# Last cross attention of a four-layer decoder: rows and context in one buffer, one key product per chunk, the mask added on VectorE

## The chip, the cores and the metric

The kernel runs on one core of one Trainium2 chip. The metric is the device time of the whole program in microseconds (us). A core has TensorE (PE in the profile; PEld is its weight loads), VectorE (DVE), ScalarE (ACT), GpSimd (POOL) and the queue engine SP. TensorE writes its results into PSUM, in banks of 2 KB per partition.

## What is computed

The program is a decoder of four layers; each has a self attention, a cross attention and a feed-forward part. The change touches only the cross attention of the last layer. For each of 8 batches, with 256 rows of width 128, 64 context rows, and 16 heads of 64:

```python
xn = layer_norm(x, g1, b1)                 # x comes in normalized once already
cn = layer_norm(context, g2, b2)
q = xn @ Wq
k = concat([cn @ Wk, xn @ Wk])             # 64 context keys, then 256 row keys
v = concat([cn @ Wv, xn @ Wv])
sim = q @ k.T * 64 ** -0.5                 # per head
sim = where(context_mask, sim, -big)       # for the context keys
sim = where(key row > query row, -big, sim)  # causal for the row keys
x = x + softmax(sim) @ v @ Wo + bo
```

## The kernel before

The program runs stage after stage, with a barrier of all engines between them. The stage in question is `L3_xattn`, line 3076, with its class `L3_xattn_lane`, line 2753. Each engine has its own instruction program and works through it strictly in order; the engines meet at semaphores.

**Lanes.** Two lanes, one batch each, run side by side. `in_turn` interleaves them: at each `yield` an engine's program passes from lane A to lane B. The loop has 4 iterations of 2 batches. A lane has two PSUM banks in a ring (`T`) and a score buffer of two banks (`scores`, one bank per head of a pair). There is one score buffer per lane.

**Ahead of the loop** the stage loads the context (`raw`), normalizes it on VectorE, turns it on TensorE (line 3123) and scales it on ScalarE into `cnT` (line 3133). Only then does VectorE take the moments of the rows (`take_moments`, line 183) and normalize them (`norm_rows`, line 195), twice, since the rows are normalized a second time with `nrm2`. POOL computes the reciprocal roots (line 204) and clears `vc` (line 2814).

**Projections**, per batch: the turned rows go to `xnT` (line 2948); 8 query chunks (line 2850); 8 key chunks, each from two products, one of 64 context columns (line 2858) and one of 256 row columns (line 2859); the values (lines 2865 and 2872). float32 products appear twice in the trace, since each goes through TensorE in two passes.

**Score steps.** An iteration then makes 16 steps of each lane: 8 pairs of heads by 2 blocks of 128 query rows. Step i has keys 0 to 191 for the first block and 0 to 319 for the second (context first). In a step of one lane:

- TensorE waits for the exponentials of the lane's step before, makes the scores of both heads (line 2886), then adds the causal mask with a product of an identity and `tri` (line 2890) and the context mask with a product of ones and `hide` (line 2892), both in bfloat16. In a step for a first block it then makes the products of weights and values of an earlier head pair (`products`, lines 2937 and 2940). It ends with the transposes of the step two back (lines 2908 and 2916).
- VectorE copies out the result of those products (line 3033, first-block steps only), takes the negated maximum of the scores (line 3037), then the reciprocal of the sums (line 3044), and copies transposed weights (lines 2996 and 3054).
- ScalarE makes the exponentials of both heads (line 2980) and the copy of line 2985.
- POOL multiplies the weights by the reciprocals (lines 2826 and 2827).

## Time and profile before

| | |
|---|---|
| median of 3 runs | 2595.01 us (2594.4 to 2599.51) |
| the profiled execution's own time | 2594.86 us |
| its span | 2592.8 us, 42054 instructions |
| PE busy | 1981.7 us, 76% |
| DVE busy | 1602.2 us, 62% |
| ACT busy | 1050.5 us, 41% |
| POOL busy | 1001.7 us, 39% |

The span is the time between the first and the last instruction; the execution's own time is 2.1 us more. Busy shares are means over twelve stages with different limits, so they do not say what bounds this stage. The stage lies between 1998 us and 2449 us of the span: the time ahead of its loop, then four iterations of 108.2 us (the output products of line 2924 begin at 2116.82, 2225.04 and 2441.46 in the first, second and fourth). A view called timeline lists instructions in order of time, with runs of the same line merged; the difference of two starts on one engine is then the time that the work between them takes.

### The profile page before, as it was taken

To read this page: it belongs to the slowest core of one execution; us is meant where nothing else is said; L and a number is where in the kernel's file an instruction comes from. 1 tells how busy PE (TensorE), PEld (TensorE's weight loads), DVE (VectorE), ACT (ScalarE), POOL (GpSimd) and SP (SyncE) were. 2 spreads that over 40 slices of the span, in tenths; PEclk is the share of its full clock that TensorE was granted. 3 is DMA by queue.
4 is the path that set the end of the run, shared out by engine and by line. 5 is a ranking of instruction groups with operands and counts; after the bars stand their busy time and mean duration, and the time that the engine had idled before them with its cause. 6 is when DMAs were issued, how large, how long until landed. Compare 5 with 4: busy or idle time off the path is not lost. (4 is left out here: it accounts for less than half of the span.)

```text
span 2592.8 us, 42054 instructions
## 1 busy us (share of the span) xinstructions
PE 1981.7 (76%) x13138; PEld 1353.8 (52%) x13142; DVE 1602.2 (62%) x4365; ACT 1050.5 (41%) x2624; POOL 1001.7 (39%) x1370
## 2 busy tenths in 40 slices
PE   5996539999488835999996557576997999999832
PEld 2554327777375413566664234354564665656522
DVE  5765625555498887666667878776764455464610
ACT  2663314545243411744654344232243445454311
POOL 3550545666421102444454331122564234252422
PEclk7998669999799956999997679788898999999967
DMA  1004411111300000000000000000000000000121
GB/s 36 1 2 177 131 56 16 19 19 20 124 26 1 0 0 0 1 1 0 0 1 1 0 0 0 1 0 1 1 2 5 1 1 0 0 0 0 38 70 54
DMA packets 42259, 52.19 MB, mean 20 GB/s; under 512 B 3984, under 2 KB 37526, under 8 KB 41488
## 3 DMA queue, kind: packets, MB, share of 16 engines
q1 hardware_dynamic: 32288, 42.75, 5.0%
q0 software_dynamic: 7664, 6.75, 1.7%
q8 instruction: 70, 1.15, 0.2%
q10 hardware_dynamic: 2176, 1.05, 0.1%
q14 instruction: 61, 0.50, 0.1%
HBM read 37.95 MB, written 12.66 MB: 20 GB/s over the span
## 5 line engine op out<-in xcount | busy, mean ns | idle before, releaser
L2980 ACT ACTIVATE l3x_lane_p<-l3x_lane_s,l3x_lane_nmax 128x192 f32<-128x192 f32 (+1 forms) x256 | 118.8, 469 | 114.4 <-DVE l3x_lane_nmax L3037 114.4
L2826 POOL TENSOR_TENSOR l3x_lane_pc<-l3x_lane_p,l3x_lane_rec 128x128 f32<-128x128 f32 x128 | 51.1, 399 | 257.0 <-DVE l3x_lane_rec L3044 255.6
L337 POOL TENSOR_TENSOR l2a_lane_p<-l2a_lane_p,l2a_lane_weight 128x512 f32<-128x512 f32 (+1 forms) x128 | 105.8, 826 | 113.0 <-DVE l2a_lane_weight L673 109.7
L573 ACT ACTIVATE l2a_lane_p<-l2a_lane_r,l2a_lane_nmax 128x128 f32<-128x128 f32 (+1 forms) x256 | 106.0, 427 | 46.3 <-DVE l2a_lane_nmax L661 46.3
L435 PE MATMUL l2a_lane_r<-l2a_lane_kbd,l2a_lane_q 128*128 128x256 f32 (+1 forms) x256 | 110.6, 517 | 0.0
L1153 DVE TENSOR_REDUCE l0a_nmax<-l0a_first 128x2 f32<-128x512 f32 x128 | 82.4, 686 | 38.1 <-PE l0a_first L943 36.2
L2827 POOL TENSOR_TENSOR l3x_lane_p<-l3x_lane_p,l3x_lane_rec 128x512 f32<-128x512 f32 (+1 forms) x128 | 105.7, 826 | 0.0
L3037 DVE TENSOR_REDUCE l3x_lane_nmax<-l3x_lane_s 128x2 f32<-128x640 f32 (+1 forms) x128 | 87.8, 687 | 24.9 <-PE l3x_lane_s L2892 24.2
L2886 PE MATMUL l3x_lane_s<-l3x_lane_k,l3x_lane_q 64*128 64x320 f32 (+1 forms) x512 | 89.9, 428 | 8.7 <-ACT l3x_lane_p L2980 8.5
L943 PE MATMUL l0a_first<-l0a_km,l0a_q 32*128 32x512 f32 x256 | 92.2, 720 | 0.8 <-DVE l0a_nmax L1153 0.8
L4116 DVE TENSOR_TENSOR l0f_act<-l0f_a,l0f_rowv 128x256 f32 x39 | 16.6, 425 | 121.3 <-PE l0f_b L3786 121.3
L393 PE MATMUL l2a_lane_r<-l2a_lane_xnT,L_attn_weights 128*128 128x256 f32 x384 | 90.5, 390 | 0.0
L661 DVE TENSOR_REDUCE l2a_lane_nmax<-l2a_lane_r 128x2 f32<-128x512 f32 (+1 forms) x128 | 71.1, 555 | 29.3 <-PE l2a_lane_r L439 25.8
L1089 ACT ACTIVATE l0a_pt<-l0a_second 128x512 f32<-128x512 f32 x128 | 69.5, 595 | 47.1 <-PE l0a_second L963 47.0
L3663 POOL DMA_INDIRECT l0f_acc<-l0f_y,l0f_back_u x39 | 62.4, 1600 | 67.7 <-DVE l0f_back_u L4098 56.5
L963 PE MATMUL l0a_second<-l0a_qv,l0a_ka 32*128 32x256 f32 x512 | 82.0, 414 | 7.5 <-ACT l0a_pt L1089 7.5
L1153 DVE TENSOR_REDUCE l3a_nmax<-l3a_first 128x2 f32<-128x256 f32 (+1 forms) x128 | 65.4, 553 | 35.3 <-PE l3a_first L955 33.6
L1089 ACT ACTIVATE l3a_pt<-l3a_second 128x384 f32<-128x384 f32 x128 | 55.8, 488 | 62.6 <-PE l3a_second L963 62.6
L393 PEld LDWEIGHTS l2a_lane_r<-l2a_lane_xnT,L_attn_weights 128*128 128x128 f32 x384 | 70.4, 192 | 15.0 <-DVEq L597 5.5
L943 PE MATMUL l3a_first<-l3a_km,l3a_q 32*128 32x256 f32 (+1 forms) x256 | 76.4, 558 | 1.2 <-DVE l3a_nmax L1153 0.8
L2328 PE MATMUL l1a_y<-l1a_diag,l1a_state 128*128 128x128 f32 x512 | 66.7, 286 | 13.3 <-DVE l1a_state L2429 13.2
L3768 PE MATMUL l0f_a<-L_ffn_weights,l0f_hT 128*128 x312 | 75.8, 387 | 0.8 <-ACT l0f_hT L3909 0.8
(794 smaller groups left out, 6071.4 us busy)
## 6 DMA issues: line engine op xcount, KB each, us to landing
L_ffn_weights<-L_ffn SPq DMA_DIRECT2D x1, 13435.0 KB, 36.0
l3f_w<-L_ffn_W SPq DMA_DIRECT2D x16, 256.0 KB, 4.1
l0f_slots<-l0f_fill SPq DMA_DIRECT2D x1, 2574.0 KB, 13.1
l0f_xs<-l0f_slots SPq DMA_DIRECT2D x39, 66.0 KB, 1.8
L_attn_weights<-L_attn SPq DMA_DIRECT2D x1, 2449.0 KB, 11.0
L_xattn_weights<-L_xattn SPq DMA_DIRECT2D x1, 2114.0 KB, 18.8
L_ffn_weights<-L_ffn SPq DMA_DIRECT2D x16, 128.0 KB, 5.3
l0f_rowv<-L_ffn SPq DMA_DIRECT2D x1, 1024.0 KB, 7.2
```

Source lines behind the costliest of these rows:

```text
L337: pool.tensor_tensor(P[:, :, 0:n], P[:, :, 0:n], by[:, i % self.PR, :].unsqueeze(2).to_broadcast([128, 2, n]), ALU.mult).then_inc(self.p_d ...
L393: mm = pe.matmul(R.bank(k)[:, r * S:(r + 1) * S], w(key + "r" * r)[:, c * 128:c * 128 + 128], xnT[:, :], start=True, stop=True)
L435: mm = pe.matmul(so, self.q_sb[:, u * self.nq // self.NP, qt * 128:qt * 128 + 128], self.kbd[:, kh:kh + 2, 0:n], start=True, stop=not self ...
L573: e = act.activation(self.P[m][:, hh, 0:n], R.bank(k)[:, hh * S:hh * S + n], ACT.Exp, bias=self.nmax[:, m, hh:hh + 1], accum_out=self.sums ...
L943: mm = pe.matmul(so, q_sb[n // 2 % 2][32 * t:32 * t + 32, chunk(n % 2), 128 * qt:128 * qt + 128], km[n // 2 % 2][32 * t:32 * t + 32, :, n ...
L963: return pe.matmul(second[i % W][:, c0:c1], ka[m // 2 % 2][32 * t:32 * t + 32, v, m % 2, 128 * kt:128 * kt + 128], qv[m % 2][32 * t:32 * t ...
L1089: act.activation(PT[G % 4][:, t, 0:c1], second[i % W][:, 0:c1], ACT.Exp).then_inc(exped, 1)
L1153: v.tensor_reduce(nmax[n % 2][:, qt, r:r + 17:16], first[i % W][:, :].rearrange("p (v k) -> p v k", v=2)[:, :, 0:k], AX.X, ALU.max, negate ...
L2827: pool.tensor_tensor(P[:, :, SC:n], P[:, :, SC:n], by.to_broadcast([128, 2, n - SC]), ALU.mult).then_inc(self.p_done, 1)
L2886: pe.matmul(self.scores[:, j * 512:j * 512 + n], self.q_sb[lo:lo + 64, u, qt * 128:qt * 128 + 128], self.k_sb[lo:lo + 64, u, 0:n], start=T ...
L2980: e = act.activation(self.P[m][:, hh, 0:n], self.scores[:, hh * 512:hh * 512 + n], ACT.Exp, bias=self.nmax[:, m, hh:hh + 1], accum_out=sel ...
L3037: v.tensor_reduce(self.nmax[:, i % self.PR, :], self.scores[:, :].rearrange("p (j k) -> p j k", j=2)[:, :, 0:n], AX.X, ALU.max, negate=Tru ...
```

## The change

The buffer `xnT` becomes `xc`, 128 x 2 x 192: the first 128 rows, the 64 context columns, the other 128 rows, and 64 unused columns. Keys, scores and weights have the same order: rows 0 to 127, context, rows 128 to 255. A key chunk is now one product of 320 columns. A new table `fence` (bfloat16, per batch) holds `tri`, `hide`, `tri` in that order; of a step's keys the last 192 are the ones with a mask, for either block. The two mask products of TensorE go. Instead VectorE adds 192 columns of `fence` to both heads' scores in PSUM, in place, and waits for its own addition before it takes the maximum. VectorE also copies the context into `xc` for each batch. POOL's multiplications read and write the new order. Ahead of the loop the work on VectorE and POOL is put in another order, and POOL fills `fence`.

```diff
+    W = 128 + SC
-        self.xnT = st.sb("xnT", [128, S])
+        self.xc = st.sb("xc", [128, QT, self.W])
-        self.P = [st.sb(f"p{i}", [128, 2, K]) for i in range(self.PR)]
+        self.P = [st.sb(f"p{i}", [128, 2, QT, self.W]) for i in range(self.PR)]
+    def fenced(self, qt):
+        return slice(self.keys_of(qt) - self.W, self.keys_of(qt))
@@ pool @@
-                pool.tensor_tensor(self.Pc[m][:, :, :], P[:, :, 0:SC], by.to_broadcast([128, 2, SC]), ALU.mult)
-                pool.tensor_tensor(P[:, :, SC:n], P[:, :, SC:n], by.to_broadcast([128, 2, n - SC]),
-                                   ALU.mult).then_inc(self.p_done, 1)
+                pool.tensor_tensor(self.Pc[m][:, :, :], P[:, :, 0, 128:self.W], by.to_broadcast([128, 2, SC]), ALU.mult)
+                pool.tensor_tensor(P[:, :, 0:nb, 0:128], P[:, :, 0:nb, 0:128],
+                                   by.unsqueeze(3).to_broadcast([128, 2, nb, 128]), ALU.mult).then_inc(self.p_done, 1)
@@ tensor @@
+        pe.wait_ge(self.ctx_in, b + 1)
         for c in range(NP):
...
-            wk = w("k")[:, c * 128:c * 128 + 128]
-            pe.matmul(T.bank(k)[:, 0:SC], wk, self.cnT[:, c0, :], start=True, stop=True)
-            pe.matmul(T.bank(k)[:, SC:K], wk, xnT[:, :], start=True, stop=True).then_inc(T.full(k), 1)
+            pe.matmul(T.bank(k)[:, 0:K], w("k")[:, c * 128:c * 128 + 128],
+                      xc[:, :, :].rearrange("p t k -> p (t k)")[:, 0:K], start=True, stop=True).then_inc(T.full(k), 1)
...
-                              self.k_sb[lo:lo + 64, u, 0:n], start=True, stop=False, tile_position=(lo, 0))
-                for j in range(2):
-                    so = self.scores[:, j * 512:j * 512 + n]
-                    pe.matmul(so[:, n - 128:n], g["identb"][:, :], g["tri"][:, :], start=False, stop=False)
-                for j in range(2):
-                    mm = pe.matmul(self.scores[:, j * 512:j * 512 + SC], g["onesb"][:, :], g["hide"][:, c0, :],
-                                   start=False, stop=True)
+                                   self.k_sb[lo:lo + 64, u, 0:n], start=True, stop=True, tile_position=(lo, 0))
                 mm.then_inc(self.s_filled, 1)
@@ vector @@
+        v.tensor_copy(self.xc[:, 0, 128:self.W], self.cnT[:, c0, :]).then_inc(self.ctx_in, 1)
...
                 v.wait_ge(self.s_filled, b * NI + i + 1)
+                both = self.scores[:, :].rearrange("p (j k) -> p j k", j=2)[:, :, self.fenced(i % QT)]
+                v.tensor_tensor(both, both, self.fence[:, c0, self.fenced(i % QT)].unsqueeze(1)
+                                .to_broadcast([128, 2, self.W]), ALU.add).then_inc(self.s_fenced, 1)
+                v.wait_ge(self.s_fenced, b * NI + i + 1)
                 v.tensor_reduce(self.nmax[:, i % self.PR, :],
@@ L3_xattn, gpsimd @@
+            for ln in lanes:
+                ln.nrm.pool(pool, 0)
             pool.wait_ge(cstep, CT + 1)
             pool.tensor_tensor(crstd[:, :], cveps[:, :], chalf[:, :], ALU.pow).then_inc(cstep, 1)
             for ln in lanes:
-                ln.nrm.pool(pool, 0)
+                ln.nrm2.pool(pool, 0)
+            for k in (0, 128 + SC):
+                pool.tensor_copy(fence[:, :, k:k + 128], g["tri"][:, :].unsqueeze(1).to_broadcast([128, B, 128]))\
+                    .then_inc(fenced, 1)
+            pool.tensor_copy(fence[:, :, 128:128 + SC], g["hide"][:, :, :]).then_inc(fenced, 1)
             for ln in lanes:
-                ln.nrm2.pool(pool, 0)
+                pool.memset(ln.vc[:, :, :], 0.0).then_inc(ln.v_set, 1)
```

The order of the instructions moves at three places. The first is TensorE in a steady pair of steps: lane B's first-block step, then lane A's second-block step (`l3x_lane_s` the scores, `l3x_lane_t` the ring's banks). Before:

```order
L2886 MATMUL l3x_lane_s<-l3x_lane_k,l3x_lane_q 128x192 x2
L2890 MATMUL l3x_lane_s<-sb_tri,sb_identb 128x128 x2
L2892 MATMUL l3x_lane_s<-sb_hide,sb_onesb 128x64 x2
L2937 MATMUL l3x_lane_t<-l3x_lane_ptc,l3x_lane_vc 128x256
L2940 MATMUL l3x_lane_t<-l3x_lane_pt,l3x_lane_v 64x256
L2940 MATMUL l3x_lane_t<-l3x_lane_pt,l3x_lane_v 64x128
L2940 MATMUL l3x_lane_t<-l3x_lane_pt,l3x_lane_v 64x256
L2940 MATMUL l3x_lane_t<-l3x_lane_pt,l3x_lane_v 64x128
L2908 MATMUL l3x_lane_t<-sb_ident,l3x_lane_p 128x128 x2
L2916 MATMUL l3x_lane_t<-sb_ident,l3x_lane_pc 128x128
L2886 MATMUL l3x_lane_s<-l3x_lane_k,l3x_lane_q 128x320 x2
L2890 MATMUL l3x_lane_s<-sb_tri,sb_identb 128x128 x2
```

With the change, at the same place:

```order
L2892 MATMUL l3x_lane_s<-l3x_lane_k,l3x_lane_q 128x192 x2
L2937 MATMUL l3x_lane_t<-l3x_lane_ptc,l3x_lane_vc 128x256
L2940 MATMUL l3x_lane_t<-l3x_lane_pt,l3x_lane_v 64x256
L2940 MATMUL l3x_lane_t<-l3x_lane_pt,l3x_lane_v 64x128
L2940 MATMUL l3x_lane_t<-l3x_lane_pt,l3x_lane_v 64x256
L2940 MATMUL l3x_lane_t<-l3x_lane_pt,l3x_lane_v 64x128
L2908 MATMUL l3x_lane_t<-sb_ident,l3x_lane_p 128x128 x2
L2916 MATMUL l3x_lane_t<-sb_ident,l3x_lane_pc 128x128
L2892 MATMUL l3x_lane_s<-l3x_lane_k,l3x_lane_q 128x320 x2
```

The two mask products behind each score product are gone; nothing else on TensorE changes place. (Rows of register arithmetic are left out here and below.)

The second is VectorE in the same steps, both lanes' first-block steps (`l3x_lane_ot` the copied products, `nmax` the maxima, `rec` the reciprocals). Before:

```order
L3033 COPY l3x_lane_ot<-l3x_lane_t 128x256
L3037 TENSOR_REDUCE l3x_lane_nmax<-l3x_lane_s 128x2
L3044 RECIPROCAL l3x_lane_rec<-l3x_lane_sums 128x2
L2996 COPY l3x_lane_pt<-l3x_lane_t 128x2x128
L3054 COPY l3x_lane_ptc<-l3x_lane_t 128x128
L3033 COPY l3x_lane_ot<-l3x_lane_t 128x256
L3037 TENSOR_REDUCE l3x_lane_nmax<-l3x_lane_s 128x2
L3044 RECIPROCAL l3x_lane_rec<-l3x_lane_sums 128x2
```

With the change, as far as the next step of lane A:

```order
L3035 COPY l3x_lane_ot<-l3x_lane_t 128x256
L3040 TENSOR_TENSOR l3x_lane_s<-l3x_lane_s,l3x_fence 128x2x192
L3043 TENSOR_REDUCE l3x_lane_nmax<-l3x_lane_s 128x2
L3050 RECIPROCAL l3x_lane_rec<-l3x_lane_sums 128x2
L2997 COPY l3x_lane_pt<-l3x_lane_t 128x2x128
L3060 COPY l3x_lane_ptc<-l3x_lane_t 128x128
L3035 COPY l3x_lane_ot<-l3x_lane_t 128x256
L3040 TENSOR_TENSOR l3x_lane_s<-l3x_lane_s,l3x_fence 128x2x192
L3043 TENSOR_REDUCE l3x_lane_nmax<-l3x_lane_s 128x2
L3050 RECIPROCAL l3x_lane_rec<-l3x_lane_sums 128x2
L2997 COPY l3x_lane_pt<-l3x_lane_t 128x2x128
```

An addition stands ahead of each reduction and behind the copy of line 3035 (3033 before).

The third is VectorE ahead of the loop (`l3x_raw` the context, `l3x_lane_xn` the rows normalized once, `again` the second time). Before:

```order
L3144 BN_STATS l3x_cstats<-l3x_raw 128x6 x4
L3147 BN_AGGR l3x_cmv<-l3x_cstats 128x2 x4
L3149 TENSOR_SCALAR l3x_cveps<-l3x_cmv 128x4
L3152 TENSOR_SCALAR l3x_raw<-l3x_raw,l3x_cmv,l3x_crstd 128x128 x4
L183 BN_STATS l3x_lane_stats<-sb_x 128x6 x2
L187 BN_AGGR l3x_lane_mv<-l3x_lane_stats 128x2 x2
L189 TENSOR_SCALAR l3x_lane_veps<-l3x_lane_mv 128x2
L183 BN_STATS l3x_lane_stats<-sb_x 128x6 x2
L187 BN_AGGR l3x_lane_mv<-l3x_lane_stats 128x2 x2
L189 TENSOR_SCALAR l3x_lane_veps<-l3x_lane_mv 128x2
L195 TENSOR_SCALAR l3x_lane_xn<-sb_x,l3x_lane_mv,l3x_lane_rstd 128x128 x4
```

With the change, behind the first moments of the rows of both lanes (lines 183 to 189), which now come first:

```order
L3159 BN_STATS l3x_cstats<-l3x_raw 128x6 x4
L3162 BN_AGGR l3x_cmv<-l3x_cstats 128x2 x4
L3164 TENSOR_SCALAR l3x_cveps<-l3x_cmv 128x4
L195 TENSOR_SCALAR l3x_lane_xn<-sb_x,l3x_lane_mv,l3x_lane_rstd 128x128 x4
L183 BN_STATS l3x_lane_again_stats<-l3x_lane_xn 128x6 x2
L187 BN_AGGR l3x_lane_again_mv<-l3x_lane_again_stats 128x2 x2
L189 TENSOR_SCALAR l3x_lane_again_veps<-l3x_lane_again_mv 128x2
L183 BN_STATS l3x_lane_again_stats<-l3x_lane_xn 128x6 x2
L187 BN_AGGR l3x_lane_again_mv<-l3x_lane_again_stats 128x2 x2
L189 TENSOR_SCALAR l3x_lane_again_veps<-l3x_lane_again_mv 128x2
L3171 TENSOR_SCALAR l3x_raw<-l3x_raw,l3x_cmv,l3x_crstd 128x128 x4
L195 TENSOR_SCALAR l3x_lane_again_xn<-l3x_lane_xn,l3x_lane_again_mv,l3x_lane_again_rstd 128x128 x4
```

The rows' first moments now stand ahead of the context's, and the scaling of the context (line 3171) comes behind the first normalizing and the second moments of the rows.

## Rows read from the trace of the kernel before

**Rows 1.** Busy time by stretch: us, PE, PEld, DVE, ACT, POOL, PEclk, DMA share, GB/s.
```profile
2046.00:2116.80 70.80, 66.67 (x535) 40.46 (x532) 46.91 (x153) 39.84 (x144) 40.59 (x68) 1.00 0.00 1
...
1740.00:1750.00 10.00, 8.25 (x46) 5.04 (x46) 9.40 (x25) 8.43 (x16) 1.45 (x2) 1.00 0.00 0
```

**Rows 2.** TensorE's timeline, one pair of steps: start us, us, engine line op, count.
```profile
2090.14 0.60 PE L2886 MATMUL l3x_lane_s<-l3x_lane_k,l3x_lane_q 64*128 64x192 f32 x4
2090.67 0.29 PE L2890 MATMUL l3x_lane_s<-sb_tri,sb_identb 128*128 128x128 bf16 x2
...
2090.85 0.68 PE L2937 MATMUL l3x_lane_t<-l3x_lane_ptc,l3x_lane_vc 128*128 128x256 f32 x2
...
2094.87 0.44 PE L2908 MATMUL l3x_lane_t<-sb_ident,l3x_lane_p 128*128 128x128 f32 x2
...
2098.59 0.60 PE L2886 MATMUL l3x_lane_s<-l3x_lane_k,l3x_lane_q 64*128 64x192 f32 x4
```

**Rows 3.** VectorE's timeline in the same pair of steps.
```profile
2095.00 0.42 DVE L3033 COPY l3x_lane_ot<-l3x_lane_t 128x256 f32<-128x256 f32 x1 [1.12 <-PE l3x_lane_t L2940]
2095.34 0.55 DVE L3037 TENSOR_REDUCE l3x_lane_nmax<-l3x_lane_s 128x2 f32<-128x384 f32 x1
2095.80 0.15 DVE L3044 RECIPROCAL l3x_lane_rec<-l3x_lane_sums 128x2 f32<-128x2 f32 x1
...
2096.20 0.28 DVE L3054 COPY l3x_lane_ptc<-l3x_lane_t 128x128 f32<-128x128 f32 x1
...
2096.47 0.82 DVE L3037 TENSOR_REDUCE l3x_lane_nmax<-l3x_lane_s 128x2 f32<-128x640 f32 x1
```

**Rows 4.** ScalarE's timeline, the first exponential after that last reduction.
```profile
2097.41 0.53 ACT L2980 ACTIVATE l3x_lane_p<-l3x_lane_s,l3x_lane_nmax 128x320 f32<-128x320 f32 x1 [0.57 <-DVE l3x_lane_nmax L3037]
```

**Rows 5.** Groups by line and shape, VectorE: count, busy us, mean ns, idle before.
```profile
L3067 DVE TENSOR_TENSOR sb_x<-sb_x,l3x_lane_t 128x256 f32 x8 | 3.4, 421 | 22.5 <-PE l3x_lane_t L2924 22.5
...
L1614 DVE TENSOR_TENSOR l1x_lane_p<-l1x_lane_s,l1x_lane_top 128x512 f32<-128x512 f32 x32 | 21.1, 681 | 0.1
```

**Rows 6.** VectorE's timeline, last step of an iteration.
```profile
2105.91 0.48 DVE L183 BATCH_NORM_STATS2 l3x_lane_stats<-sb_x 128x6 f32 x2
...
2106.82 0.82 DVE L3037 TENSOR_REDUCE l3x_lane_nmax<-l3x_lane_s 128x2 f32<-128x640 f32 x1
```

**Rows 7.** TensorE's timeline, query and key products of the second iteration.
```profile
2125.10 7.17 PE L2850 MATMUL l3x_lane_t<-l3x_lane_xnT,L_xattn_weights 128*128 128x256 f32 x32 [0.44 <-ACT l3x_lane_xnT L2948]
2132.11 0.33 PE L2858 MATMUL l3x_lane_t<-l3x_cnT,L_xattn_weights 128*128 x2
...
2132.77 0.33 PE L2858 MATMUL l3x_lane_t<-l3x_cnT,L_xattn_weights 128*128 x2
```

**Rows 8.** Timeline of all engines ahead of the stage's loop.
```profile
2002.01 0.38 DVE L3147 BATCH_NORM_AGGREGATE l3x_cmv<-l3x_cstats 128x2 f32<-128x6 f32 x4
2002.42 0.17 DVE L3149 TENSOR_SCALAR l3x_cveps<-l3x_cmv 128x4 f32<-128x4 f32 x1
...
2003.81 1.11 DVE L3152 TENSOR_SCALAR l3x_raw<-l3x_raw,l3x_cmv,l3x_crstd 128x128 f32<-128x128 f32 x4 [1.21 <-POOL l3x_crstd L3110]
...
2006.26 0.78 ACT L3133 ACTIVATE l3x_cnT<-l3x_lane_s,L_xattn_weights 128x512 f32<-128x512 f32 x1 [10.65 <-PE l3x_lane_s L3123]
...
2009.84 0.60 DVE L195 TENSOR_SCALAR l3x_lane_xn<-sb_x,l3x_lane_mv,l3x_lane_rstd 128x128 f32<-128x128 f32 x2 [0.33 <-POOL l3x_lane_rstd L204]
2010.35 0.48 DVE L183 BATCH_NORM_STATS2 l3x_lane_again_stats<-l3x_lane_xn 128x6 f32<-128x128 f32 x2
...
2012.17 0.60 DVE L195 TENSOR_SCALAR l3x_lane_again_xn<-l3x_lane_xn,l3x_lane_again_mv,l3x_lane_again_rstd 128x128 f32<-128x128 f32 x2
...
2012.90 0.68 PE L2841 MATMUL l3x_lane_t<-sb_ident,l3x_lane_again_xn 128*128 128x128 f32 x2 [6.75 <-DVE l3x_lane_again_xn L195]
```

**Rows 9.** Groups by line and shape, POOL.
```profile
L2827 POOL TENSOR_TENSOR l3x_lane_p<-l3x_lane_p,l3x_lane_rec 128x512 f32<-128x512 f32 x64 | 66.5, 1039 | 0.0
...
L2814 POOL MEMSET l3x_lane_vc<- 128x1024 f32 x2 | 1.9, 951 | 0.1
```

More of the change, by code:

```diff
@@ L2769, with __init__ @@
     OUT = I0 + 4 * NP
-    def __init__(self, st, lane, lanes, g, w, cnT):
-        self.g, self.w, self.cnT = g, w, cnT
+    def __init__(self, st, lane, lanes, g, w, cnT, fence):
+        self.g, self.w, self.cnT, self.fence = g, w, cnT, fence
         NP, K = self.NP, self.K
@@ L2793, in __init__ @@
         self.rec = st.sb("rec", [128, self.PR, 2])
+        self.ctx_in = st.sem("ctx_in")
         self.ctx2_done, self.vc_half, self.v_set = st.sem("ctx2_done"), st.sem("vc_half"), st.sem("v_set")
+        self.s_fenced = st.sem("s_fenced")
         self.s_filled, self.max_done, self.exp_done = st.sem("s_filled"), st.sem("max_done"), st.sem("exp_done")
@@ L2813, in pool_setup @@
         self.nrm2.pool_setup(pool)
-        pool.memset(self.vc[:, :, :], 0.0).then_inc(self.v_set, 1)
     def pool(self, pool, b):
@@ L2850, in tensor @@
                 mm = pe.matmul(T.bank(k)[:, j * S:(j + 1) * S], w("q")[:, c * 128:c * 128 + 128],
-                               xnT[:, :], start=True, stop=True)
+                               xc[:, :, 0:128], start=True, stop=True)
             mm.then_inc(T.full(k), 1)
             yield
+        pe.wait_ge(self.ctx_in, b + 1)
         for c in range(NP):
@@ L2864, in tensor @@
             T.wait_free(pe, b, k)
-            pe.matmul(T.bank(k)[:, :], xnT[:, t * 128:t * 128 + 128], w("v")[:, hf * 512:hf * 512 + 512],
+            pe.matmul(T.bank(k)[:, :], xc[:, t, 0:128], w("v")[:, hf * 512:hf * 512 + 512],
                       start=True, stop=True).then_inc(T.full(k), 1)
@@ L2885, in tensor @@
                     lo = self.d * j
[L2886 to L2893 removed]
+                    mm = pe.matmul(self.scores[:, j * 512:j * 512 + n], self.q_sb[lo:lo + 64, u, qt * 128:qt * 128 + 128],
+                                   self.k_sb[lo:lo + 64, u, 0:n], start=True, stop=True, tile_position=(lo, 0))
                 mm.then_inc(self.s_filled, 1)
@@ L2947, in scalar @@
         T.wait_filled(act, b, self.XT)
-        act.activation(self.xnT[:, :], T.bank(self.XT)[:, 0:S], ACT.Identity, scale=w("g1"), bias=w("b1"))\
+        act.activation(self.xc[:, :, 0:128], T.bank(self.XT)[:, 0:S].rearrange("p (t q) -> p t q", t=QT), ACT.Identity,
+                       scale=w("g1"), bias=w("b1"))\
             .then_inc(T.free(self.XT), 1)
@@ L2979, in scalar @@
                 for hh in range(2):
-                    e = act.activation(self.P[m][:, hh, 0:n], self.scores[:, hh * 512:hh * 512 + n], ACT.Exp,
+                    e = act.activation(self.P[m][:, hh, :, :].rearrange("p t k -> p (t k)")[:, 0:n], self.scores[:, hh * 512:hh * 512 + n], ACT.Exp,
                                        bias=self.nmax[:, m, hh:hh + 1], accum_out=self.sums[:, m, hh:hh + 1])
@@ L3088, in L3_xattn @@
     cnT = st.sb("cnT", [128, B, SC])
+    fence = st.sb("fence", [128, B, L3_xattn_lane.K], BF16)
     raw_in, half_set = st.sem("raw_in"), st.sem("half_set")
+    fenced = st.sem("fenced")
     cstep, cfilled, cn_done = st.sem("cstep"), st.sem("cfilled"), st.sem("cn_done")
-    lanes = [L3_xattn_lane(st, n, LANES, g, w, cnT) for n in range(LANES)]
+    lanes = [L3_xattn_lane(st, n, LANES, g, w, cnT, fence) for n in range(LANES)]
     cps = lanes[0].scores
@@ L3140, in _ @@
             v.wait_ge(loaded, 16)
+            for ln in lanes:
+                ln.nrm.take_moments(v, 0)
             v.wait_ge(raw_in, 16)
@@ L3149, in _ @@
             v.tensor_scalar(cveps[:, :], cmv[:, :, 1], EPS, None, ALU.add).then_inc(cstep, 1)
+            for ln in lanes:
+                ln.nrm.norm_rows(v, 0)
+            for ln in lanes:
+                ln.nrm2.take_moments(v, 0)
             v.wait_ge(cstep, CT + 2)
@@ L3153, in _ @@
                     .then_inc(cstep, 1)
-            v.wait_ge(cn_done, 1)
+            for ln in lanes:
+                ln.nrm2.norm_rows(v, 0)
             for ln in lanes:
                 v.wait_ge(ln.v_set, 1)
-                ln.nrm.take_moments(v, 0)
-            for ln in lanes:
-                ln.nrm.norm_rows(v, 0)
-            for ln in lanes:
-                ln.nrm2.take_moments(v, 0)
-            for ln in lanes:
-                ln.nrm2.norm_rows(v, 0)
+            v.wait_ge(cn_done, 1)
+            v.wait_ge(fenced, 3)
             with v.Fori(0, B // LANES) as i:
```

7 lines of the change are left out of this document (3 added, 4 removed).

## Prediction

> **What bounds the kernel now.** The page's total says little, so I read three views of the stage in this order: busy time by stretch, the timeline of one pair of score steps engine by engine, and the waits in it. In the loop of the first iteration TensorE is busy for 66.67 of 70.80 us at full clock (1.00 is the upper of its two levels, 2.4 GHz), VectorE for 46.91 [rows 1]. TensorE is the bound, and not by far. One pair of steps of both lanes (a first-block and a second-block step each) runs from one score product of lane A to the next, 2090.14 to 2098.59: **8.45 us** [rows 2]. Eight such pairs and their ends make the 72 us of an iteration's steps.
>
> Behind TensorE a second chain is nearly as long. Each lane has one score buffer: scores, maximum, exponentials, next scores, one after the other. In a first-block step VectorE does not reach the maximum until it has copied out the products (it stands behind them in program order), so the two lanes hand each other along on VectorE. The last reduction of the piece starts at 2096.47, the exponential at 2097.41 and the next scores at 2098.59 [rows 2 to 4], with no slack in between. The reader should see that what is put on VectorE between copy and reduction has no cover of its own there.
>
> **Term 1, the mask.** TensorE loses 0.18 us per step and lane (2090.67 to 2090.85 [rows 2]); four of these leave it 8.45 - 4 x 0.18 = 7.73 us per pair. VectorE gains one addition of 2 x 192 elements per step and lane, and a wait for itself. The trace has no VectorE instruction that writes PSUM. Its additions out of PSUM take 0.421 us for 256 elements and 0.681 us for 512 [rows 5]; 384 lie half way, **0.55 us**, and these two are the ends of the range. An instruction that waits for its own engine's last one starts 0.03 us after its end (2002.01 + 0.38, then 2002.42 [rows 8]), while others start 0.08 us before it (2095.00 + 0.42, then 2095.34 [rows 3]). So an addition moves its reduction by 0.58 us.
>
> Now the chain, from lane A's first-block scores to its next ones:
> - 2090.14 to 2094.87 on TensorE (scores, products and transposes of A, scores and products of B), less two masks: 4.73 - 0.36 = 4.37; then 0.13 to the copy on VectorE [rows 2, 3]. Sum 4.50.
> - VectorE for lane B: copy 0.34, the new addition 0.58, reduction 0.46, reciprocal and copy 0.40, last copy 0.28 - 0.08 = 0.20 [rows 3]. Sum 6.48.
> - VectorE goes on with lane A's second-block step, whose scores have been ready meanwhile: the new addition 0.58, reduction to exponential 0.94, exponentials to next scores 1.18 [rows 2 to 4]. Sum **9.18 us**.
>
> Without the two additions this chain was 8.02 plus the two masks, 8.38, just under TensorE's 8.45. With them it is the bound: +0.73 us per pair. An iteration has seven such distances, 5.1 us. In its last step the two lanes' reductions stand in one line on VectorE with the moments of the next rows between them (2105.91, 2106.82 [rows 6]), so both additions are paid, less one mask: 1.16 - 0.18 = 1.0. That is 6.1 per iteration, and **+24.4 us** for four. Sixteen additions per iteration lie on the path, 64 in all: 0.13 more or less for one is 8.3 us.
>
> A rule speaks for more. The Trainium skill, page "Perfetto Trace Analysis", section "Optimizing Scalar/DVE Operations", gives a VectorE instruction about 60 ns of overhead on SBUF and about 125 ns on PSUM. No row here shows a result written to PSUM; by that page 0.065 more per addition would be 4.2 us more, an estimate that is no part of my sum.
>
> **Term 2, the keys.** A chunk takes 0.66 us now (2132.11 to 2132.77). The 32 query products of 256 columns take 7.01 us, 0.219 each [rows 7]. A product of 320 columns at that rate is 0.274, its two passes 0.55. That saves 0.11 per chunk; 8 chunks x 2 lanes x 4 iterations = 64 make **-7.0 us**. The copies that empty the banks are no bound (a lane fills a bank every second chunk). The other end is nothing saved, if the short products were hidden; I take the query rate, since it is the same engine with the same weights' shape.
>
> **Term 3, ahead of the loop.** Both lanes' first moments now fit into the wait for the context. Behind the small addition (2002.42, next start 0.09 later) come the first normalizing of two lanes, 2 x 0.51 (2009.84 to 2010.35), and their second moments, 1.82 (2010.35 to 2012.17). So the context's scaling starts at 2005.35 instead of 2003.81, and `cnT` is complete at 2006.26 + 0.78 + 1.54 = 2008.58 [rows 8]. TensorE's loop starts some 0.1 later instead of at 2012.90: **-4.2 us**. POOL now fills `fence`, 2560 columns, and clears `vc` last; VectorE's loop waits for both. By POOL's 1.04 us for 512 columns and 0.95 for a clearing [rows 9] that is 5.2 + 1.9 behind the second moments and their root, about 2006, so 2013. TensorE needs VectorE's new context copies only at the first key product, behind the queries' 7.0 us [rows 7], so after 2015.7. Costed at nothing; if POOL took 3 us more it would begin to show. POOL's multiplications with the new pattern cost nothing either: they end well ahead of their transposes.
>
> **Sum.** 2594.86 + 24.4 - 7.0 - 4.2 = 2608.1; the median of the runs is 2595.01, the same within 0.2. **Forecast 2608 us**, 13 slower. About 0.2% (5.2 us) is what a measurement here can tell from no change.
>
> **Rivals.**
> - *The addition is cheap (ends level, not slower).* If it costs what 256 elements cost and the reduction starts under its end as neighbours do, it moves the reduction by 0.42 - 0.08 = 0.34. Then 64 x 0.24 = 15.4 come off: 2592.7. It decides at 0.58 - 13/64 = 0.38 us per addition. For it: nothing but the absence of a row that writes PSUM. Against it: elements cost 1 ns each in the two rows, and the wait is in the code.
> - *TensorE stays the bound (faster).* Then the loop gains what TensorE loses: 0.72 x 8 x 4 = 23.0, and the time is 2594.9 - 23.0 - 11.2 = 2561. The Trainium skill, page "Perfetto Trace Analysis", section "Identifying the Most-Contended Engine", says to relieve the engine with the highest occupancy, and that is TensorE here, by rows 1. Against it stands the chain: 9.18 is 1.45 above 7.73, and the lanes would have to overlap on VectorE in a way that its program order forbids.
> - *TensorE's clock falls (slower still).* It would idle 1.4 us in 9.2. At an average of 0.85 its 4.37 in the chain grow by 0.77: 32 x 0.77 = 25, so 2633. Against it: in 1740 to 1750 it was busy for 8.25 of 10 us and kept 1.00 [rows 1], and the new loop has 8.4 of 10.
> - *The change does not take effect* is excluded by the order of the instructions.
>
> **Chances.** The forecast 0.70, all of it slower by over 0.2%. Cheap addition 0.19, of which 0.14 within 0.2% and 0.05 faster. TensorE bound 0.06, faster. Clock 0.05, slower. Faster 0.11, same 0.14, slower 0.75. The forecast's own range is 2600 to 2618 (8.3 either way, and the keys up to 7 less a gain, not both at once). For 8 in 10 it goes down into the cheap addition, to 2596, and up to 2621.
>
> **What would show it.** Right: additions of about 0.55 us with the reduction just behind; a pair of steps of 9.2 us; TensorE idle some 1.4 us per pair, waiting for the exponentials; additions on VectorE without idle time between lane B's copy and lane A's reduction; key chunks of 0.55; the loop's first transposes near 2008.7; clock 1.00. Wrong: an addition under 0.4 us, pairs that stay at 8.4 or below, a clock below 1.00 in the steps, or a first key product that waits for VectorE.

## The result, and the profile after

The change is **slower**: median 2615.61 us (5 runs, 2614.38 to 2626.15) against 2594.4 us of the kernel before (5 runs, 2588.61 to 2599.51). The ratio is 1.0093, 95% interval 1.0072 to 1.0114, so 19 to 30 us. The forecast was 2608, the range 2596 to 2621.

The profiled execution took 2614.38 us, its span is 2612.3. It understates the loss. Its stage began 7.39 us earlier than in the profile of before (POOL's first small clearing of the stage, `chalf`, at 1990.72, before at 1998.11), though nothing ahead of it is changed. In the profiles of this study it began anywhere from 1990.45 to 2001.95, and single runs of one kernel lie 10 us apart. So I measure the stage by itself, from that clearing to the start of the last output products: 443.35 us before (1998.11 to 2441.46), 470.03 after (1990.72 to 2460.75). **The stage grew by 26.7 us**, twice the forecast 13.2. A second profile of the change gave 470.05.

The steady loop first. The timeline of all engines, one pair of steps of the change:

```profile
2084.36 0.60 PE L2892 MATMUL l3x_lane_s<-l3x_lane_k,l3x_lane_q 64*128 64x192 f32 x4
...
2086.45 0.42 DVE L3035 COPY l3x_lane_ot<-l3x_lane_t 128x256 f32<-128x256 f32 x1 [0.36 <-PE l3x_lane_t L2940]
...
2086.79 0.56 DVE L3040 TENSOR_TENSOR l3x_lane_s<-l3x_lane_s,l3x_fence 128x384 f32<-128x384 f32 x1
...
2086.80 0.81 PE L2892 MATMUL l3x_lane_s<-l3x_lane_k,l3x_lane_q 64*128 64x320 f32 x4
...
2087.38 0.56 DVE L3043 TENSOR_REDUCE l3x_lane_nmax<-l3x_lane_s 128x2 f32<-128x384 f32 x1
...
2088.25 0.28 DVE L3060 COPY l3x_lane_ptc<-l3x_lane_t 128x128 f32<-128x128 f32 x1
...
2088.45 0.56 DVE L3040 TENSOR_TENSOR l3x_lane_s<-l3x_lane_s,l3x_fence 128x384 f32<-128x384 f32 x1
...
2088.94 0.81 PE L2892 MATMUL l3x_lane_s<-l3x_lane_k,l3x_lane_q 64*128 64x320 f32 x4 [0.63 <-ACT l3x_lane_p L2981]
2089.04 0.82 DVE L3043 TENSOR_REDUCE l3x_lane_nmax<-l3x_lane_s 128x2 f32<-128x640 f32 x1
...
2089.97 0.53 ACT L2981 ACTIVATE l3x_lane_p<-l3x_lane_s,l3x_lane_nmax 128x320 f32<-128x320 f32 x1 [1.09 <-DVE l3x_lane_nmax L3043]
...
2091.15 0.60 PE L2892 MATMUL l3x_lane_s<-l3x_lane_k,l3x_lane_q 64*128 64x192 f32 x4 [0.70 <-ACT l3x_lane_p L2981]
...
2093.62 0.60 PE L2892 MATMUL l3x_lane_s<-l3x_lane_k,l3x_lane_q 64*128 64x192 f32 x4
```

The chain of the prediction stands there. The copy at 2086.45, which waited for the products, is followed at once by the addition, the reduction, small copies, and the next addition at 2088.45; the reduction at 2089.04 releases the exponential at 2089.97, and that the scores at 2091.15. Nothing on VectorE waits in between. TensorE now idles 0.63 and 0.70 us per pair for the exponentials. A pair took 8.45 before [rows 2]; lane B's scores at 2084.36 and 2093.62 are **9.26** apart.

The addition and the reduction as groups of the page (count, busy us, mean ns, idle before), to be read beside [rows 5], and the waits of TensorE in the first iteration's steps:

```profile
L3043 DVE TENSOR_REDUCE l3x_lane_nmax<-l3x_lane_s 128x2 f32<-128x640 f32 (+1 forms) x128 | 88.4, 691 | 4.4
...
L3040 DVE TENSOR_TENSOR l3x_lane_s<-l3x_lane_s,l3x_fence 128x384 f32<-128x384 f32 x128 | 71.3, 557 | 11.1 <-PE l3x_lane_s L2892 10.5
```

```profile
PE l3x_lane_s L2892 <- ACT l3x_lane_p L2981: 12.0, 15, 2.4
PE l3x_lane_t L2937 <- ACT l3x_lane_pt L2986: 1.3, 1, 1.3
```

Busy time by stretch (columns as in [rows 1]; PEclk is the third number from the end). Before, every such stretch from 2020 to 2450 showed 1.00:

```profile
2030.00:2040.00 10.00, 5.61 (x29) 2.92 (x29) 8.00 (x19) 4.70 (x19) 2.45 (x6) 0.80 0.00 0
2040.00:2050.00 10.00, 9.76 (x57) 5.65 (x59) 7.59 (x21) 5.34 (x20) 5.59 (x9) 0.86 0.01 2
2070.00:2080.00 10.00, 8.23 (x54) 4.79 (x56) 7.91 (x23) 5.33 (x20) 5.47 (x9) 1.00 0.00 1
2100.00:2110.00 10.00, 7.79 (x47) 4.95 (x47) 8.44 (x33) 3.65 (x10) 5.94 (x10) 0.83 0.01 2
2150.00:2160.00 10.00, 8.27 (x34) 4.26 (x32) 7.90 (x20) 4.28 (x18) 4.86 (x9) 0.55 0.00 0
```

In the steady pairs the clock is whole. At the head and the tail of an iteration it is not. The head of the first iteration on TensorE shows what stood ahead of the fall:

```profile
2030.20 0.92 PE L2892 MATMUL l3x_lane_s<-l3x_lane_k,l3x_lane_q 64*128 64x192 f32 x8
2033.52 0.81 PE L2892 MATMUL l3x_lane_s<-l3x_lane_k,l3x_lane_q 64*128 64x320 f32 x4 [2.40 <-ACT l3x_lane_p L2981]
2034.59 0.81 PE L2892 MATMUL l3x_lane_s<-l3x_lane_k,l3x_lane_q 64*128 64x320 f32 x4 [0.26 <-ACT l3x_lane_p L2981]
2037.12 1.01 PE L2892 MATMUL l3x_lane_s<-l3x_lane_k,l3x_lane_q 64*128 64x192 f32 x4 [1.73 <-ACT l3x_lane_p L2981]
```

There are no products and transposes yet. TensorE waits 2.40, 0.26 and 1.73 us, and then four passes of 192 columns take 1.01 us instead of 0.60: the lower of the two levels, 1.2 GHz. Before, the first gaps there were 1.06 us each, and the clock stayed at 1.00:

```profile
2047.50 0.81 PE L2886 MATMUL l3x_lane_s<-l3x_lane_k,l3x_lane_q 64*128 64x320 f32 x4 [1.06 <-ACT l3x_lane_p L2980]
```

At the tail too the slow products start behind a gap that grew, 1.29 us at 2100.99 against 0.56 before (at 2107.61).

Ahead of the loop, the rows that answer to [rows 8, 9]:

```profile
1998.11 1.11 DVE L3171 TENSOR_SCALAR l3x_raw<-l3x_raw,l3x_cmv,l3x_crstd 128x128 f32<-128x128 f32 x4
...
1998.97 2.13 POOL L3124 COPY l3x_fence<-sb_tri 128x1024 bf16<-128x1024 bf16 x2
1999.13 3.57 DVE L195 TENSOR_SCALAR l3x_lane_again_xn<-l3x_lane_xn,l3x_lane_again_mv,l3x_lane_again_rstd 128x128 f32<-128x128 f32 x4
...
2001.05 0.61 POOL L3126 COPY l3x_fence<-sb_hide 128x512 bf16<-128x512 bf16 x1
2001.60 1.99 POOL L3128 MEMSET l3x_lane_vc<- 128x1024 f32 x2
...
2001.66 0.69 PE L2847 MATMUL l3x_lane_t<-sb_ident,l3x_lane_again_xn 128*128 128x128 f32 x2 [1.21 <-ACT l3x_cnT L3147]
...
2003.90 0.23 DVE L3004 COPY l3x_lane_ctx<-l3x_cnT 128x128 f32 x1 [1.20 <-POOL l3x_lane_vc L3128]
```

From the clearing of `chalf` to the first transposes it is now 10.94 us (1990.72 to 2001.66), before 14.79 (1998.11 to 2012.90).

**The stage in pieces**, us:

| | before | after | difference | forecast |
|---|---|---|---|---|
| `chalf` to first transposes | 14.79 | 10.94 | -3.85 | -4.2 |
| to the first scores | 31.87 | 28.54 | -3.33 | -1.75 |
| score steps, 4 iterations | 288.18 | 327.63 | +39.45 | +24.4 |
| 3 stretches between iterations' steps | 108.51 | 102.92 | -5.59 | -5.25 |
| sum | 443.35 | 470.03 | +26.68 | +13.2 |

The steps of the four iterations took 81.19, 81.83, 81.83 and 82.78 us, before 72.05 each. The error of the forecast is in that row.

### The profile page after: what moved, and what is told of

It reads as the page before. It is cut to its first block and busy times, and to the rows that moved or that the text cites. A ratio compares the mean times of both kernels' runs of the same rounds, so it can differ in the third digit from the quotient of the medians.

```text
span 2612.3 us, 40925 instructions
## 1 busy us (share of the span) xinstructions
PE 1968.5 (75%) x12502; PEld 1328.4 (51%) x12502; DVE 1673.0 (64%) x4501; ACT 1051.6 (40%) x2624; POOL 1004.5 (38%) x1373
## 3 DMA queue, kind: packets, MB, share of 16 engines
q8 instruction: 68, 1.11, 0.2%
## 5 line engine op out<-in xcount | busy, mean ns | idle before, releaser
L2892 PE MATMUL l3x_lane_s<-l3x_lane_k,l3x_lane_q 64*128 64x320 f32 (+1 forms) x512 | 97.4, 465 | 47.4 <-ACT l3x_lane_p L2981 47.4
L2892 PEld LDWEIGHTS l3x_lane_s<-l3x_lane_k,l3x_lane_q 64*128 64x128 f32 x512 | 42.4, 202 | 79.9 <-ACT l3x_lane_p L2981 66.8
L2328 PE MATMUL l1a_y<-l1a_diag,l1a_state 128*128 128x128 f32 x512 | 68.1, 290 | 13.8 <-DVE l1a_state L2429 13.8
L3040 DVE TENSOR_TENSOR l3x_lane_s<-l3x_lane_s,l3x_fence 128x384 f32<-128x384 f32 x128 | 71.3, 557 | 11.1 <-PE l3x_lane_s L2892 10.5
```

Of the source, the lines that this page charges most:

```text
L2892: mm = pe.matmul(self.scores[:, j * 512:j * 512 + n], self.q_sb[lo:lo + 64, u, qt * 128:qt * 128 + 128], self.k_sb[lo:lo + 64, u, 0:n], st ...
```

## The experiments

No run leaves work out; e4, e5 and e8 add some. "Stage" is the measure above; in the two kernels that were profiled twice it repeats to 0.02 and 0.05 us, while medians carry the 10 us between single runs, so I read the stage first.

**a0: the change once more.** No edit.

> The changed kernel as it is, for comparison on the same chip. From its first profile: 2615 us, a pair of score steps 9.26 us, the score steps of an iteration 81 us against 72 before, TensorE's clock below 1.00 in the first ten and the last ten us of the steps of each iteration.

Measured: median 2624.07 (6 runs), ratio 1.011 (1.009 to 1.0129), stage 470.05, steps 81.19 to 82.78 again. The stage repeats to 0.02 us, and the dips of the clock stand in the same places.

**e1: masks back on TensorE.** POOL's filling of `fence` and the wait for it go too; the rest of the change is kept.

```diff
+                at = n - 128 if qt else 0
+                for j in range(2):
+                    pe.matmul(self.scores[:, j * 512 + at:j * 512 + at + 128], g["identb"][:, :], g["tri"][:, :],
+                              start=False, stop=False)
+                for j in range(2):
+                    mm = pe.matmul(self.scores[:, j * 512 + 128:j * 512 + self.W], g["onesb"][:, :], g["hide"][:, c0, :],
+                                   start=False, stop=True)
...
-                v.tensor_tensor(both, both, self.fence[:, c0, self.fenced(i % QT)].unsqueeze(1)
-                                .to_broadcast([128, 2, self.W]), ALU.add).then_inc(self.s_fenced, 1)
-                v.wait_ge(self.s_fenced, b * NI + i + 1)
...
-            for k in (0, 128 + SC):
...
-            v.wait_ge(fenced, 3)
```

> One buffer, one key product per chunk and the new order ahead of the loop stay; the mask goes back to two TensorE products per head, and VectorE adds nothing. Theory (the addition on VectorE's chain is the whole loss, the other parts gain 7.0 and 4.2): pairs back at 8.45 us, clock 1.00 throughout the steps, 2594.4 - 11.2 = 2583 us. Rival (the new layout costs something itself, in POOL's or ScalarE's new patterns or in the setup): pairs longer than 8.45, 2594 us or more.

Measured: median 2580.6 (12 runs), ratio 0.9965 (0.9949 to 0.9981). Stage 433.24, steps 72.05, clock 1.00. The whole loss is the mask on VectorE: the steps, 39.45 us longer in the change, are back at their length before. Between the stages of e1 and the change lie 36.8 us only, because without the filling of `fence` e1 reaches its first transposes 12.88 us behind `chalf`, the change 10.94 (e10 shows what stands there), and takes 0.7 us more from there to the first scores. Keys and new order together are worth 10.1 us of stage.

**e3: the copy of the products behind the reduction instead of ahead of the addition.** VectorE's program order only.

```diff
-            j = i - LAG - 1
-            if j >= 0 and j % QT == QT - 1:
...
-                v.tensor_copy(self.OT[:, u, :], T.bank(k)[:, 0:S]).then_inc(T.free(k), 1)
             if i < NI:
...
                                 AX.X, ALU.max, negate=True).then_inc(self.max_done, 1)
+            j = i - LAG - 1
+            if j >= 0 and j % QT == QT - 1:
...
+                v.tensor_copy(self.OT[:, u, :], T.bank(k)[:, 0:S]).then_inc(T.free(k), 1)
```

> The changed kernel; on VectorE the copy of the products stands behind the maximum instead of ahead of the addition. Theory (the loss comes from the order on VectorE: the addition waits behind a copy that waits for TensorE's products): the chain of first-block steps loses the wait for the products, and the pair falls to about 8.4 us; 7 x 0.8 x 4 = 22 off, 2593 us. Rival (VectorE has too much work in all, wherever it stands): the pair stays at 9.2 us and the time at 2612 or more.

Measured: median 2599.75 (12 runs), ratio 1.0019 (1.0005 to 1.0033), stage 446.01: 24.0 us of the loss gone. VectorE's timeline in e3:

```profile
2083.09 0.56 DVE L3037 TENSOR_REDUCE l3x_lane_nmax<-l3x_lane_s 128x2 f32<-128x384 f32 x1
...
2083.94 0.42 DVE L3045 COPY l3x_lane_ot<-l3x_lane_t 128x256 f32<-128x256 f32 x1 [0.29 <-PE l3x_lane_t L2940]
...
2085.14 0.57 DVE L3034 TENSOR_TENSOR l3x_lane_s<-l3x_lane_s,l3x_fence 128x384 f32<-128x384 f32 x1
2085.74 0.82 DVE L3037 TENSOR_REDUCE l3x_lane_nmax<-l3x_lane_s 128x2 f32<-128x640 f32 x1
```

Addition and reduction no longer wait for the products that TensorE makes behind the scores; they run beside them, and the copy waits instead. The pair is 8.48 us, with the same 128 additions. The steps still take 75.6 to 76.5: the head stretch 2040 to 2050 showed clock 0.76.

**e4: seven extra products in the first two steps of each iteration** (lane B, query weights, result never read), to keep TensorE busy in its gaps.

```diff
+                fill = {0: 4, 1: 3}.get(i, 0) if self.awake else 0
+                for _ in range(fill):
+                    T.wait_free(pe, b, self.I0)
+                    pe.matmul(T.bank(self.I0)[:, 0:256], w("q")[:, 0:128], xc[:, :, 0:128], start=True, stop=True)
```

> The changed kernel with 7 more float32 products of 256 columns per iteration on TensorE, into a ring bank that nobody reads before it is written anew: 4 behind lane B's first scores, 3 behind its second, where TensorE idles 2.4 and 1.7 us. Theory (the clock falls after these idle times and costs some 2 to 3 us per iteration at the head of the steps): clock 1.00 there, 8 to 10 us faster than the change, 2606 us. Rival (the fallen clock is hidden behind VectorE, or does not follow from the idle time): within 3 us of the change, or slower by the added products.

Measured: median 2612.41 (6 runs), ratio 1.0073 (1.0056 to 1.0091), stage 459.81, that is 10.2 less than the change. Its stretches:

```profile
2030.00:2040.00 10.00, 8.38 (x47) 5.18 (x48) 8.41 (x20) 4.99 (x20) 3.13 (x6) 1.00 0.01 2
2040.00:2050.00 10.00, 9.08 (x61) 5.01 (x57) 7.95 (x24) 5.35 (x20) 5.22 (x10) 1.00 0.00 0
...
2100.00:2110.00 10.00, 8.40 (x63) 5.46 (x62) 9.43 (x38) 2.81 (x7) 5.91 (x9) 1.00 0.01 2
```

More work for TensorE, and the stage is shorter. The steps took 79.20, 79.99, 79.12 and 79.12; the 79.99 is the one iteration whose tail still dipped (0.83 from 2210 to 2220). So the additions alone cost 7.1 us per iteration at full clock, 28.4 in all, and **the clock costs 11.1** (327.63 less 79.20 and three times 79.12). The pair stays at 9.26: the clock had no part in that. Of the 11.1, 6.2 lie in the heads (first scores to lane A's seventh: 23.93 and three times 24.56 in the change, 22.85 in e4) and 4.9 in the tails (lane A's fifteenth scores to the output products: 20.24 to 21.20, against 19.33 and less). All four heads kept 1.00 with products in their gaps. The tails kept it in three iterations of four, though e4 adds nothing near them and has the same gap of 1.29 us there; why is not shown.

**e5: the addition twice.** The mask is added two times; what was masked stays masked.

```diff
+                for again in (1, 2):
                     v.tensor_tensor(both, both, self.fence[:, c0, self.fenced(i % QT)].unsqueeze(1)
                                     .to_broadcast([128, 2, self.W]), ALU.add).then_inc(self.s_fenced, 1)
-                v.wait_ge(self.s_fenced, b * NI + i + 1)
+                    v.wait_ge(self.s_fenced, 2 * (b * NI + i) + again)
```

> The addition of the mask is done twice in every step (the masked scores come out masked still; nothing else changes). Theory (the additions lie bare on the chain between copy and exponential): the steady pair grows by two additions with their waits, 2 x 0.59, from 9.26 to 10.44 us, and the time by 64 x 0.59 = 38 us, to 2650, and by up to 8 more for the head of each iteration, where the lanes have no products to hide anything, 2658 at most if TensorE's clock is no lower than in the change. Rival (an addition costs 0.34 on the path, as neighbours overlap): +22, 2634. Rival (half of the additions is hidden by other waits): +19, 2631.

Measured: median 2668.19 (4 runs), ratio 1.0279 (1.0252 to 1.0306), stage 514.43, 44.4 over the change. The pair grew by 1.35 to 10.61, not by 1.18:

```profile
2082.65 0.42 DVE L3035 COPY l3x_lane_ot<-l3x_lane_t 128x256 f32<-128x256 f32 x1 [0.96 <-PE l3x_lane_t L2940]
2082.99 1.16 DVE L3041 TENSOR_TENSOR l3x_lane_s<-l3x_lane_s,l3x_fence 128x384 f32<-128x384 f32 x2
2084.18 0.56 DVE L3044 TENSOR_REDUCE l3x_lane_nmax<-l3x_lane_s 128x2 f32<-128x384 f32 x1
...
2085.25 0.41 DVE L3035 COPY l3x_lane_ot<-l3x_lane_t 128x256 f32<-128x256 f32 x1
```

The copy at 2085.25 no longer waits (in the change it had waited 0.36). Lane A's first-block addition, which that wait covered, is on the chain now too: three additions of 0.59, less the 0.43 that lay between (1.50 from reduction to copy in the change, 1.07 here), is 1.34. No addition is cheap on this chain; both rivals fall.

**e6: e1 and e3 together** (masks on TensorE, copy behind).

> Masks on TensorE as in the kernel before, and VectorE copies the products out behind the reduction instead of ahead of it. Theory (without the additions TensorE is the bound and VectorE's order has slack): the pair stays at 8.45 us, clock 1.00, span as in e1, 2576, median within 0.2% of 2580. Rival (the order is worth something by itself, about what it gave with the additions in, 12 to 24 us): 2556 to 2568.

Measured: median 2583.2 (10 runs), ratio 0.9951 (0.9935 to 0.9966), stage 433.12 against e1's 433.24. The order on VectorE is worth 24 us with the additions and 0.1 without, which is no more than the spread.

**e8: e3 and e4 together** (copy behind, extra products).

> All masks on VectorE, copy behind the reduction, and seven extra products whose result nobody reads in the first steps of each iteration. Theory (in e3 the steady pair is back at 8.48 us, and what is left of its loss, 3.9 us per iteration, is the head at clock 0.76 to 0.90, 3.1, and the end): with the head's clock at 1.00 the first score product to the seventh of lane A takes 21 us instead of 23.2; 8 to 9 us off e3, span 2589, median 2590. Rival (the head is slow because the additions are bare there, whatever the clock): the clock is 1.00 and the head still takes over 22.5, span 2595 or more.

Measured: median 2596.76 (10 runs), ratio 1.0 (0.9978 to 1.0022), stage 440.41, 5.6 less than e3, clock 1.00 throughout. That falls between the two cases. The stretch from the first scores to lane A's seventh takes 22.09 us in the first iteration, in e3 23.16, before 20.04. So about a third of what e3 still lost there was the clock (over the four iterations 5.6 of 13.8 us), and the rest the additions of the first steps. That those are bare because there are no products for them to lie beside is read from the program and not tested by itself.

**e7: copy behind, and the masks shared.** VectorE adds them in first-block steps from step 4 on, TensorE makes the others (under `if not on_v` stand e1's mask products).

```diff
+    def on_vector(self, i):
+        return i >= 4 and i % QT == 0
@@ tensor @@
+                    on_v = self.on_vector(i)
-                                   self.k_sb[lo:lo + 64, u, 0:n], start=True, stop=True, tile_position=(lo, 0))
+                                   self.k_sb[lo:lo + 64, u, 0:n], start=True, stop=on_v, tile_position=(lo, 0))
+                if not on_v:
...
@@ vector @@
+                if self.on_vector(i):
...
```

> Copy behind the reduction, and the masks shared: VectorE adds them in the first-block steps from step 4 on, TensorE makes them in the second-block steps and in the first four. Theory (e3 left TensorE idle 0.64 us per pair behind the second-block reductions, and nowhere else): without the additions in those steps the chain on VectorE is short enough for TensorE to be the bound, with two masks in place of four per pair: 8.45 - 0.36 = 8.09 us. That is 0.36 x 6 = 2.2 per iteration off e1, clock 1.00 throughout, so span 2567 and about 9 us below e6. Rival (first-block additions are on the chain too, since the reduction of lane B stands ahead of lane A's): the pair stays at 8.4 to 8.5, span 2576. Rival (TensorE idles more and its clock falls): clock under 1.00 in the steps, span above 2576.

Measured: median 2578.77 (5 runs), ratio 0.9926 (0.9902 to 0.9951). Stage 423.40, steps 70.25 in each iteration, pair 8.15. This stretch is exactly one pair of e7:

```profile
2068.74:2076.89 8.15, 8.15 (x62) 4.81 (x61) 6.49 (x19) 4.85 (x19) 4.74 (x8) 1.00 0.00 1
```

TensorE is busy for all of it. The span, 2578.5, missed the expected 2567 because this execution began the stage at 2001.36, e1's at 1991.81; the stage is 9.8 shorter than e1's.

**e12: e7 again, more rounds.**

> e7 once more, more rounds, beside e9 to e11 on one chip. Theory: steps of an iteration 70.25 (pair 8.14, clock 1.00), the stage 5.6 us shorter than in e1, and about 17 us faster than before, ratio 0.993 or 0.994. Rival (e7's lead over e6 was the spread of the runs): ratio 0.995 or above, no better than e6.

Measured: median 2574.69 (6 runs), ratio 0.9928 (0.9905 to 0.9951), stage 423.35. It beats both kernels: its stage is 20 us shorter than before's and 47 shorter than the change's. Against e1 the stage is 9.9 shorter, not 5.6: 7.3 of it in the steps, the rest ahead of the loop (see below).

**e11: e7 with the copy ahead of the addition again.**

> The masks shared as in e7, but the copy of the products stands ahead of the addition again, as in the change. Theory (the additions of first-block steps stand bare behind that copy): the pair is the change's 9.26 less one addition of 0.59 = 8.67, above TensorE's 8.14; steps of an iteration about 73 instead of 70.25, 10 us slower than e7, near e1. Rival (with the second-block additions gone VectorE has enough slack in either order): the pair stays at 8.14.

Measured: median 2584.64 (7 runs), ratio 0.998 (0.9959 to 1.0001), stage 435.67, steps 73.31, pair 8.65. TensorE waits again in each pair:

```profile
2070.76 0.81 PE L2897 MATMUL l3x_lane_s<-l3x_lane_k,l3x_lane_q 64*128 64x320 f32 x4 [0.48 <-ACT l3x_lane_p L2994]
...
2079.41 0.81 PE L2897 MATMUL l3x_lane_s<-l3x_lane_k,l3x_lane_q 64*128 64x320 f32 x4 [0.47 <-ACT l3x_lane_p L2994]
```

One bare addition less than in the change, 9.26 to 8.65: 0.61 us, as its length and wait say.

**e9: the kernel before with the new keys only**, and **e10: the kernel before with the new order ahead of the loop only.** Edits: for e9, e1 with `take_moments`, `norm_rows`, POOL's clearing of `vc` and the roots at their old places; for e10, before with them at the new places.

> The kernel before with the keys by one product per chunk (rows and context in one buffer, the query-side loads from it), masks on TensorE, and the old order ahead of the loop. Theory (64 chunks of 0.55 instead of 0.66): 1.86 us off each distance from one iteration's last output product to the next's first scores (36.17 to 34.3), -7.0 in all, score steps unchanged at 72.05; by the profile about 4 us slower than e1 in the stretch from the context's moments to the first transposes. Rival (the short products were hidden behind the copies that empty the banks): no difference to before.

> The kernel before with only the new order ahead of the loop. Theory: -4 us from the context's moments to TensorE's first transposes, and no more than that if nothing else hangs on it; if TensorE's clock rises earlier in the query products, because it worked a shorter time before, up to 1.5 more. Each iteration as before: 72.05 for the steps, 36.17 between. Rival (VectorE waits at the loop's door for POOL's clearings): the first copies of VectorE start later than 3 us behind the first transposes, and the gain is under 2.

Measured, e9: ratio 0.9982 (0.9966 to 0.9998), stage 434.20, 34.30 instead of 36.17 between iterations, steps 72.05. The four key blocks give 7.5. Another 1.7 lies in the first iteration's query products (8.14 us against 9.81 before), with nothing changed ahead of them. They take 8.05 to 8.23 us in all nine profiles of kernels that fill `fence` (the change among them), 9.07 to 9.21 in e1, e6 and e10: that repeats by kernel, so it is not plain chance, but no run shows its cause. From the context's moments to the first transposes e9 took 10.90 us, 1.9 more than e1, not 4; the next run tells why.

Measured, e10: ratio 1.0009 (0.9994 to 1.0025), stage 440.59. `chalf` to first transposes fell by 2.16 only, though VectorE does not wait at the loop's door as the rival had it. The timeline of e10 there:

```profile
1999.67 2.76 DVE L3158 TENSOR_SCALAR l3x_raw<-l3x_raw,l3x_cmv,l3x_crstd 128x128 f32<-128x128 f32 x4
...
2000.52 1.83 POOL L3115 MEMSET l3x_lane_vc<- 128x1024 f32 x2
2000.69 2.57 DVE L195 TENSOR_SCALAR l3x_lane_again_xn<-l3x_lane_xn,l3x_lane_again_mv,l3x_lane_again_rstd 128x128 f32<-128x128 f32 x4
```

and the four scalings of `raw` as one row (ns: least, median, most):

```profile
L3158 DVE TENSOR_SCALAR l3x_raw<-l3x_raw,l3x_cmv,l3x_crstd x4: 342/343/1994, 1999.7 to 2000.4; 128x128 f32<-128x128 f32 x4
```

The fourth scaling starts 0.08 us ahead of POOL's clearings, ends 0.08 behind them, and takes 1.99 us instead of 0.34. In the change POOL's copies to `fence` come first, and it is the second normalizing that is slowed: 3.57 us for four, where four scalings of the same shape take 1.11 undisturbed.

## Why the prediction was right in kind and short in size

**What bounds the kernel: right.** TensorE was the bound before, with the chain just under it. e1, e3, e5 and e11 each move the pair as that chain says. That the median, 2615.61, lay in the range is partly luck: the stage grew by 26.7 us, which is 2621 on the 2594.4 of before, at the very end of the range, and a0's median was 2624.07.

**Term 1, the steady pair: right.** The parts, from lane A's scores at 2081.89 (2091.15 less 9.26): to the copy 4.56 (forecast 4.50), to the second-block addition 2.00 (1.98), that addition 0.59 (0.58), reduction to scores 2.11 (2.12). Sum 9.26 against 9.18. The addition took 0.557 us against 0.55; the Trainium skill's PSUM overhead of page "Perfetto Trace Analysis", section "Optimizing Scalar/DVE Operations" (0.065 more) does not show in 0.557, which lies on the line between the two additions of [rows 5], both of which read PSUM too. All three read PSUM, so an overhead for PSUM can be in each of them; that a write to PSUM adds more is not seen.

**Term 1, the size of an iteration: wrong, +39.45 against +24.4.** The step that went wrong is "an iteration has seven such distances, 5.1 us", which counts head and tail like the middle, with the clock taken as whole. Two things were left out:

- *The clock at the ends, 11.1 us.* I listed it as a rival of 5% and looked for it in the steady pair, where TensorE is busy 8.4 of 10 us and the clock indeed held. The places to look were the head and the tail of each iteration. In the head TensorE is busy 5.61 of 10 us, and its gaps grow when an addition is put in each (1.06 to as much as 2.40); 6.2 us lie there, and e4 gave them back by extra work in those gaps. 4.9 lie in the tails; e4 gave back most of these too, 10.2 in all, without touching them. There the fall comes behind a gap of 1.29 us (0.56 before), but in e4 that same gap brings it in one iteration of four, so the gap alone does not decide it.
- *The head at full clock, about 2.5, and small change.* First scores to lane A's seventh take 22.85 in e4 against 20.04 before: +2.8, not 3 x 0.73 = 2.2. The four middle pairs take 37.02 against 33.78 (+3.2, forecast 2.9), the tail 19.33 against 18.23 (+1.1, forecast 1.0). Together 7.1 instead of 6.1 per iteration, 4.0 in all.

**Term 2, the keys: right.** 1.86 per iteration against 1.75.

**Term 3, ahead of the loop: right in sum, by luck in its parts.** -3.85 against -4.2. POOL's fill of `fence` took 2.74 (2.13 and 0.61), not the 5.2 that I estimated from additions in float32, so VectorE was at the door at 2003.90, long before the key products at 2011.19. But I had costed POOL's work at nothing for VectorE, and e10 shows that it is not: with the clearing beside the scaling the term would have been -2.2.

**The rivals.** Cheap addition: false by 0.557 and e5. *TensorE stays the bound*: false here. The rule of the page, as the prediction applied it, led the wrong way: relieved by four masks a pair, TensorE ended 0.81 us later. The prediction also left out a part of it. The Trainium skill, page "Perfetto Trace Analysis", section "Identifying the Most-Contended Engine", states the rule with a limit: TensorE is to be judged by the useful work of its products and the busy share of its weight loads, not by the products' busy time. By the latter, 40.46 of 70.80 us, TensorE did not stand above VectorE's 46.91 [rows 1], so the rule does not plainly name TensorE here. What I wrote against the rival, that the program order forbids the overlap, is the point: e3 changes that order alone and the pair is 8.48. Clock: true in part, at another place and at under half of its 25 us.

The sum of the misses in the stage: 11.1 clock, 4.0 head and pairs, 0.35 less gain ahead of the loop, against 0.5 more from the keys and 1.4 more from the first query products (also seen in e9, cause open): 13.5 us.
